# A two-block decoder on one core: redrawn step order, key fills moved into it, loads and puts reordered

### Which function is being tuned?

```python
x = _layernorm(x + _L0_attn_ref(x, L0_attn_w_attn, L0_attn_w_proj))       # linear attention
x = _layernorm(x + _L0_xattn_ref(x, ctx_1024, ctx_1024, ...))             # cross attention
x = _layernorm(x + _L0_ffn_ref(x, L0_ffn_weights, L0_ffn_scale, L0_ffn_bias))
x = _layernorm(x + _L1_attn_ref(x, L1_attn_w_qkv, ...))                   # self attention
x = _layernorm(x + _L1_xattn_ref(x, ctx_1024, ctx_1024, ...))             # cross attention
x = _layernorm(x + _L1_ffn_ref(x, L1_ffn_w_freq_real, L1_ffn_w_freq_imag, L1_ffn_bias))
```

### What was edited?

The durations by which the step order is drawn are replaced: a put takes 1.85 us to issue and a get 1.65 us, and their landing follows from the bytes at 205 GB/s behind a shared queue plus 1.5 us. `WAY` goes from 0 to 0.6, so the rank of a step includes the length of the chain that still hangs on it, and `STAGGER` from 0 to 25, which ranks sequence 0 before 1, 2 and 3; `LEAD`, `SLACK`, `START` and `FIRST` have other values. The six fills of the key tiles KM leave the front of ScalarE's program and become steps named `keys`, ordered with the others. They read the weights WL instead of the constants as a source that is scaled by zero. The constant tables are loaded in two parts, the Fourier tables later; the loads of the context go from ScalarE's queue to SyncE's, behind the weights. In a put of q or k the two copies of the high part are sent when ScalarE has made it, and the low part when VectorE has made that.

```diff
--- before.py
+++ after.py
@@ -56,15 +56,15 @@
     in_group = r[:, None] % QUAD // DH == r[None, :] // VW
     parts = {
         "ident": np.eye(P),
-        "cos": np.cos(k),
-        "sin": np.sin(k),
-        "nsin": -np.sin(k),
         "state0": in_group & (r[:, None] // QUAD % 2 == 0),
         "state1": in_group & (r[:, None] // QUAD % 2 == 1),
         "head": (r[:, None] % QUAD // DH == np.arange(J)[None, :]),
         "ones": (r[:, None] == MAX_ROWS + np.arange(TILE)[None, :]),
         "tailmask": (r[:, None] % TAIL >= P - TAIL_AT),
         "eps": EPS_DEN * (r[:, None] % HALF == DH),
+        "cos": np.cos(k),
+        "sin": np.sin(k),
+        "nsin": -np.sin(k),
         "later": -FAR * (r[:, None] > r[None, :]),
     }
     at, out = {}, []
@@ -149,6 +149,8 @@
             step[1], [("pe", .4), ("dve", .4)])
     if kind == "store":
         return [("sp", .4)]
+    if kind == "keys":
+        return [("act", 1.95)]
     if kind in ("xt", "turn"):
         return [("pe", .46), ("act", .5)]
     if kind in ("q", "k") and layer == LIN:
@@ -158,9 +160,9 @@
     if kind == "wipe":
         return [("pool", 1.2)]
     if kind in ("q", "k"):
-        return [("pe", .9), ("act", .6), ("dve", .65), ("put", 1.05), ("get", 1.4)]
+        return [("pe", .9), ("act", .6), ("dve", .65), ("put", 1.85), ("get", 1.65)]
     if kind == "kx":
-        return [("pe", .3), ("act", .3), ("dve", .3), ("put", 1.05), ("get", 1.4)]
+        return [("pe", .3), ("act", .3), ("dve", .3), ("put", 1.85), ("get", 1.65)]
     if kind == "ktok":
         return [("pe", .46), ("act", .5)]
     if kind == "v":
@@ -172,7 +174,7 @@
     if kind == "max":
         return [("pe", .26), ("dve", .6)] if layer == SELF else [("pe", .2), ("dve", .4)]
     if kind == "shift":
-        return [("pe", .46), ("act", .5), ("put", .36), ("get", .7)]
+        return [("pe", .46), ("act", .5), ("put", .45), ("get", .6)]
     if kind == "scores":
         return [("pe", .47), ("act", .92)]
     if kind == "xscores":
@@ -194,7 +196,10 @@
 
 
 ENGINE_OF = {"put": "sp", "get": "sp"}
-SETTLE = {"pe": .25, "act": .17, "dve": .14, "pool": .12, "sp": .1, "put": 2.4, "get": 2.6}
+KBYTES = {"q": 768, "k": 768, "kx": 231, "shift": 16}
+GBPS = 205.
+LATENCY = 1.5
+SETTLE = {"pe": .25, "act": .17, "dve": .14, "pool": .12, "sp": .1, "put": 5., "get": 5.}
 SCORES_KINDS = ("scores", "xscores", "lin_scores")
 VALUES_KINDS = ("values", "xvalues", "lin_values")
 
@@ -229,12 +234,14 @@
 def needs(step, n):
 
     kind, s = step[:2]
-    if kind == "prep":
+    if kind in ("prep", "keys"):
         return []
     layer = step[2] if kind != "store" else FFN1
     if n:
         if kind == "q" and layer == SELF and n == 4:
             return [(("wipe", s, SELF), 0)]
+        if kind == "xscores" and step[4] == 2:
+            return [(("prep", "ffn0"), 0), (("prep", "ffn1"), 2)]
         if kind == "state" and n == 1:
             return [(("q", s, LIN), 0)]
         return []
@@ -316,6 +323,7 @@
         units = [unit_of(x) for x in lines[-1]]
         lines.append([x for i, x in enumerate(units) if x not in units[:i]])
     preps = [("prep", n) for n in ("ffn0", "ffn1", X0, SELF, X1)]
+    preps += [("keys", c, e) for c in range(CONTEXTS) for e in range(TILE)]
     return [x for s in range(B) for x in chain_steps(s)] + preps, lines
 
 
@@ -365,6 +373,7 @@
     held = [None] * BANKS
     score_held = []
     turned, planes = [], []
+    dma_free = 0.
     left = {}
     for x in every:
         if x[0] in SCORES_KINDS:
@@ -391,7 +400,7 @@
     def ready_time(x, n):
         if n == 0 and x in before and (before[x], 0) not in end:
             return None
-        t = end[x, n - 1] if n else FIRST.get(x, FIRST.get(x[0], 0.) if x[0] == "prep" or x[2:] in ((LIN,), (X0,)) else 0.)
+        t = end[x, n - 1] if n else FIRST.get(x, FIRST.get(x[0::2], FIRST.get(x[0], 0.)))
         for y in needs(x, n):
             if y not in end:
                 return None
@@ -405,6 +414,12 @@
             if (last, 0) not in end:
                 return None
             t = max(t, end[last, 0])
+        if x[0] in ("k", "kx") and n == 4:
+            for e in range(TILE):
+                key = "keys", out.context[x[1], block_of(x[2])], e
+                if (key, 0) not in end:
+                    return None
+                t = max(t, end[key, 0])
         if claim_stage(x) is not None and n <= 1:
             c = context_for(x)
             if c is None:
@@ -445,7 +460,7 @@
 
     def rank(x, n):
 
-        return LEAD.get((x[0], n), LEAD.get(x[0], 0.)) - (PREP_LATE if x[0] == "prep" else STAGGER * x[1]) + \
+        return LEAD.get((x[0], n), LEAD.get(x[0], 0.)) - (PREP_LATE if x[0] in ("prep", "keys") else STAGGER * x[1]) + \
             WAY * length(x, n)
 
     wanted, asked = {}, {}
@@ -505,7 +520,11 @@
         out.order[e].append((x, n))
         free[e] = begin + dur
         begun[x, n] = begin
-        end[x, n] = begin + dur + SETTLE[kind]
+        if kind in ("put", "get"):
+            dma_free = max(dma_free, begin + .35) + KBYTES[x[0]] * 1.024 / GBPS
+            end[x, n] = dma_free + LATENCY
+        else:
+            end[x, n] = begin + dur + SETTLE[kind]
         todo[x] += 1
         offered.discard(x)
         if todo[x] == len(parts[x]):
@@ -522,17 +541,18 @@
 
 
 BANKS = 3
-WAY = 0
-STAGGER = 0
+WAY = 0.6
+STAGGER = 25
 IDLE = 100.
 PREP_LATE = 0.
 WIDE_LATE = 0.
-START = {"pe": 8., "act": 6., "dve": 8., "pool": 6., "sp": 9.}
-FIRST = {"xt": 11., "kx": 14., "prep": 26.}
-SLACK = {"pe": 0.1, "dve": 0.35, "act": 0.35}
-LEAD = {"max": 50, "shift": 180, "scores": -20, "xscores": -20, "lin_scores": 30, "values": 100, "xvalues": 10,
-        "lin_values": -80, "norm": 10, "turn": -20, "y": 70, "ln": -120, "xt": -20, "q": 20, "k": 60, "v": 20,
-        "kx": 110, "vx": 40, "bias": -40, "state": 120, "planes": -50, "ktok": -100}
+START = {"pe": 5., "act": 5., "dve": 5., "pool": 26., "sp": 15.}
+FIRST = {("xt", 0, LIN): 5.5, ("xt", 1, LIN): 7., ("xt", 2, LIN): 8.5, ("xt", 3, LIN): 10., ("k", LIN): 8.5,
+         ("q", LIN): 8.5, ("v", LIN): 8.5, "prep": 26., "keys": 25.}
+SLACK = {"pe": 0.1, "dve": 0.1, "act": 0.15}
+LEAD = {"shift": 40, "scores": -30, "xscores": -10, "lin_scores": -20, "values": -40, "xvalues": 160,
+        "lin_values": 80, "norm": 10, "turn": 170, "y": 60, "ln": -170, "k": 200, "v": 50, "kx": -40, "vx": -120,
+        "bias": -50, "state": 80, "planes": 50, "ktok": 30}
 
 
 PLAN = plan()
@@ -552,6 +572,8 @@
             return "heads_out"
         if kind in SCORES_KINDS:
             return "probs"
+        if kind == "keys":
+            return "keyed"
         if kind in ("q", "k", "kx"):
             return "exped" if step[2] == LIN else "hi"
         return "x_out" if kind == "ln" else "copied"
@@ -682,7 +704,6 @@
         zeroed = sem("zeroed")
         q_zeroed = sem("q_zeroed")
         cleared = sem("cleared")
-        keys_set = sem("keys_set")
         stored = sem("stored")
         dve_self = sem("dve_self")
         pool_self = sem("pool_self")
@@ -758,9 +779,11 @@
             room = flat(Z[s])
             return room[:, 0:S], room[:, S:2 * S]
 
-        NW = 24
+        NW = 25
         FIRST_USED = sorted(range(CONTEXTS), key=lambda c: [c != PLAN.context[s, 0] for s in range(B)], reverse=False)
         N_ZERO = 3
+        first = WL[:, 0:1]
+        WIDE_ROW = bass.AP(tensor=first.tensor, offset=first.offset, ap=[list(first.ap[0]), [0, T]])
         N_TABLES = 1
         N_LIN = 1
         block = ctx.enter_context(nc.Block())
@@ -768,9 +791,10 @@
         @block.sync
         def _(sp):
             row = lambda r: bass.AP(tensor=r.tensor, offset=r.offset, ap=[[0, P]] + [list(a) for a in r.ap])
-            sp.dma_start(C[:, :], const[:, 0:CONST_AT["later"][0]]).then_inc(tables_in, 16)
+            n = CONST_AT["cos"][0]
+            sp.dma_start(C[:, 0:n], const[:, 0:n]).then_inc(tables_in, 16)
+            sp.dma_start(WL[:, :], w_lin).then_inc(lin_in, 16)
             sp.dma_start(LATER, const[:, CONST_AT["later"][0]:CONST_AT["later"][1]]).then_inc(mask_in, 16)
-            sp.dma_start(WL[:, :], w_lin).then_inc(lin_in, 16)
             for dst, src in ((WX[X0][:, :, :], wx0), (BK[X0][:, :], bk0), (WLP[:, :], w_lin_proj),
                              (WQ[X0][:, :], wq0.rearrange("p a d -> p (a d)")), (BQ[X0][:, :], bq0),
                              (OB[X0][:, :], row(bx0_row[1])), (WF0[:, :], w_ffn0), (F0R[:, :, :], row(ffn0_row)),
@@ -780,6 +804,9 @@
                              (WQ[X1][:, :], wq1.rearrange("p a d -> p (a d)")), (BQ[X1][:, :], bq1), (BK[X1][:, :], bk1),
                              (OB[X1][:, :], row(bx1_row[1])), (WFR[:, :, :], w_freq), (F1R[:, :], row(ffn1_row))):
                 sp.dma_start(dst, src).then_inc(weights_in, 16)
+            sp.dma_start(C[:, n:], const[:, n:CONST_AT["later"][0]]).then_inc(weights_in, 16)
+            for s in range(B):
```

(22 more changed lines are left out.)

### What did one profiled run look like?

One profiled execution on the slowest core, in us unless ns is written; L12 is line 12 of the kernel. 1 busy time (PEld: TensorE's weight loads), 2 busy tenths in 40 slices (PEclk: granted clock), 3 DMA queues, 4 the chain that ended last, 5 costly groups with the idle time before them and its releaser, 6 DMA issues.

```text
span 727.5 us, 10995 instructions
## 1 busy us (share of the span) xinstructions
PE 632.3 (87%) x4130; PEld 349.3 (48%) x4130; DVE 379.0 (52%) x929; ACT 376.2 (52%) x555; POOL 82.9 (11%) x150
## 2 busy tenths in 40 slices
PE   1899989898999589995999669999599989997981
PEld 1577666454775234552445435445344445443531
DVE  0521336363444269862777347876298457423612
ACT  6534535535148510554645736547455756674462
POOL 6300100001002200002000300001200100000122
PEclk9999989889599975998999969999899999998995
DMA  7000221313000730006000550002400160031000
GB/s 191 1 2 3 67 48 31 88 29 91 1 5 7 199 82 2 3 13 165 1 2 3 149 138 4 3 1 77 114 27 3 46 158 4 4 84 30 5 25 19
DMA packets 30147, 34.96 MB, mean 48 GB/s; under 512 B 4368, under 2 KB 17296, under 8 KB 30096
## 3 DMA queue, kind: packets, MB, share of 16 engines
q1 hardware_dynamic: 27408, 32.90, 17.6%
q10 hardware_dynamic: 2688, 1.36, 0.6%
HBM read 18.34 MB, written 15.92 MB: 47 GB/s over the span
## 4 chain that ended last, share of the span: by engine, by line
PE 77%; DMA 7%; ACT 5%; DVE 4%; issue 3%; SPq 3%; ACTq 1%; POOL 0%; POOLq 0%
PE BANK L1254 12%; PE BANK L1256 8%; PE OTP L1309 8%; PE SC L1276 7%; PE SC L1219 5%; DMA QS<-QD 4%; PE OTP L1324 4%; PE SC L1290 4%; PE SC L1294 4%; PE OTP L1321 4%; PE BANK L1346 3%; PE OTP L1238 3%; PE SC L1214 3%; DMA QD<-OT 2%; PE BANK L1158 2%
## 5 line engine op out<-in xcount | busy, mean ns | idle before, releaser
L968 ACT ACTIVATE PR<-SC 128x1024 f32<-128x1024 f32 x192 | 190.9, 1022 | 158.8 <-PE SC L1276 95.6
L1069 DVE TENSOR_REDUCE NEG<-BANK 128x1 f32<-128x512 f32 x256 | 158.1, 683 | 52.7 <-PE BANK L1254 52.7
L1073 DVE TENSOR_REDUCE NEG<-BANK 128x2 f32<-128x308 f32 x256 | 105.8, 472 | 74.3 <-PE BANK L1256 73.8
L1254 PE MATMUL BANK<-KM,QS 120*128 120x512 f32 x256 | 106.9, 491 | 34.3 <-DMA QS<-QD 32.7
L1254 PEld LDWEIGHTS BANK<-KM,QS 120*128 120x128 f32 x256 | 48.6, 205 | 101.8 <-DVE NEG L1069 59.7
L1256 PE MATMUL BANK<-KM,QS 120*128 120x308 f32 x256 | 76.2, 378 | 17.5 <-issue 16.9
L1276 PE MATMUL SC<-QS,KM 122*128 122x512 f32 x256 | 84.6, 421 | 0.7 <-ACT PR L968 0.7
L1256 PEld LDWEIGHTS BANK<-KM,QS 120*128 120x128 f32 x256 | 46.4, 208 | 61.6 <-DVE NEG L1073 28.2
L1309 PE MATMUL OTP<-PR,VA 128*32 128x512 f32 x512 | 70.6, 624 | 3.7 <-ACT PR L968 3.7
L959 ACT ACTIVATE PR<-SC 128x1024 f32<-128x1024 f32 x32 | 32.8, 1024 | 64.8 <-PE SC L1219 64.7
L1276 PEld LDWEIGHTS SC<-QS,KM 122*128 122x128 f32 x256 | 47.2, 199 | 16.8 <-ACT PR L968 8.4
(11 more groups left out here) (122 smaller groups left out, 679.8 us busy)
## 6 DMA issues: line engine op xcount, KB each, us to landing
QD<-OT SPq DMA_DIRECT2D x36, 256.0 KB, 3.3
QS<-QD SPq DMA_DIRECT2D x48, 192.0 KB
KD<-QS SPq DMA_DIRECT2D x12, 256.0 KB, 3.0
KM<-KD SPq DMA_DIRECT2D x16, 192.0 KB
KD<-Z SPq DMA_DIRECT2D x24, 77.0 KB, 2.2
KM<-KD SPq DMA_DIRECT2D x32, 57.8 KB
X<-in_x_dram ACTq DMA_DIRECT2D x4, 256.0 KB, 6.7
out_dram<-X SPq DMA_DIRECT2D x4, 256.0 KB, 2.3
```

The source lines that it names most:

```text
L968: nc.scalar.activation(PR[:, slot, 2 * half:2 * half + 2, :], place[:, :, :], ACT.Exp, scale=SCALE)\
L1069: nc.vector.tensor_reduce(NEG[c][:, b, qt, 2 * at + u:2 * at + u + 1], bank[:, :], AX.X, ALU.max, negate=True).then_inc(sems["reduced"], 1)
L1073: nc.vector.tensor_reduce(NEG[c][:, b, qt, first:first + 2 * TILE - 1:2], bank[:, 0:TILE * S].rearrange("p (e n) -> p e n", e=TILE), AX.X, ...
L1254: ins = mm(bank[:, :], QS[c][r, at // TILE, g, t], KM[c][r, g, at % TILE, :], start=True, stop=True)
```

### How fast was the old version?

| | before |
|---|---|
| time, median of 3 runs | 728.92 us (719.64 to 734.19) |
| profiled execution | 729.27 us, span 727.5 us |
| granted TensorE clock, mean | 0.919 of full speed |
| TensorE matmul busy | 632.3 us (87%) |
| VectorE busy | 379.0 us (52%) |
| ScalarE busy | 376.2 us (52%) |
| GpSimd busy | 82.9 us (11%) |
| DMA traffic | 34.96 MB, 48 GB/s over the span |

### Faster or slower?

Run time went down by 8.3%.

The changed kernel takes 664.32 us (660.2 to 668.82). The kernel before, run beside it, has a median of 726.85 us. One of its four runs, 734.19 us, fell in a slow state of the core and is left out of the ratio, which is 0.917, 95% interval 0.907 to 0.928: 8.3%, or about 60 us, faster. The forecast was 699 us, with a range of 672 to 731 us.

A forecast was written before the change was run, and what follows sets the result against it. The prediction took TensorE to bound the kernel, busy 632.3 us of 727.5 us. Its terms, 5 + 24 + 4 + 8 less about 10 us, gave about 30 us: from 729 to 699 us, range 672 to 731 us.

The forecast's parts named there:

- the waits: TensorE's waits for q and k through DRAM: about half of the 49.6 us, 24 us, would be filled with other work.
- the start: Key fills off ScalarE's front and a shorter first load: about 8 us go, 3 us allowed for queued copies, net 5 us.
- the early high parts: In puts of q and k, high parts sent before low ones: 0.4 us per round trip, 4 us in the sum.
- The clock term: TensorE's granted clock in stretches with gaps, 0.80 and 0.73: fewer gaps should return about 8 us in all.
- New gaps: Idle time that the redrawn step order opens elsewhere: about 10 us given back, taken off the gain.
- The danger that was named: Sequences run in step, no filler left, waits grow by a third: near 745 us; slower by over 2% had chance 0.12.

### Why was the prediction wrong: the right mechanism, the waits sized by half, the start turned over?

**The main cause.** The change is about 60 us faster because the step order no longer leaves TensorE idle while q and k travel through DRAM, and because TensorE's clock no longer falls behind those gaps. The old plan allowed 7.45 us from the put of q to the first row maximum; a trip read in the trace of before took 15.0 us. The redrawn order alone, put into the old kernel with loads, puts and key fills as they were, took 666.37 us against the 664.32 us of the whole change, and TensorE's waits for these trips fell from 49.6 to 3.8 us. The old order with transfers cut to an eighth took 654.58 us, with 50.0 us less idle time. The first run shows that the order is enough; the second that the round trips are what the old order lost on, by their length or their traffic.

In the profiled runs the gain of 60.5 us is 42.9 us less idle time (95.2 to 52.3) and 17.6 us less matmul time. The forecast of about 30 us had counted 23 us of idle time (5 for the start, 24 for the waits, 4 for the early high parts, less 10) and 8 us for the clock.

**The waits were the largest term, and were sized by half.** The prediction counted 32.7 us of waits for QS and 16.9 us of stalls marked "issue" before the cross attention's maxima as one cause, 49.6 us. That reading was right: with short transfers both went. But it had only half of it filled, since four sequences share three contexts. In the changed kernel 1.8 us of waits behind KM are left. The step that failed is "about half of the 49.6 us": there was other work for nearly every gap. The sharing of contexts was a reason that no row had shown.

**The clock term was too small.** 8 us were expected. The 4130 matmuls are the same, and they were busy 632.3 us before, 614.7 us after, and 604.6 us with the order alone: 17.6 to 27.7 us. The prediction had priced one 50 us stretch with a clock of 0.73 at 13 us and then claimed 8 us for the whole kernel. The Trainium skill, page "Trainium Kernel Development and Optimization", section "Performance Expectations", calls matmul busy time a bad measure of how close a kernel is to its limit, since matmuls are pipelined. This trace agrees that it is a bad measure, here because of the clock: one set of matmuls has three busy times. So "TensorE is 87% busy" did not mean that only 13% could be had.

**New gaps were sized about right.** 10 us were taken off for gaps that the new order opens. With the order alone the waits for the round trips fell by about 46 us (49.6 to 3.8), but all idle time only by 36.5 us (95.2 to 58.7), so some 9 us came back elsewhere.

**The start, "the surest term", gave nothing.** The prediction had about 8 us go there, 5 us net. The first projection does start 11.6 us earlier, at 7.91 us instead of 19.51 (before, then after):

```profile
19.51 4.61 PE L1158 MATMUL BANK<-XT,WL 128*128 128x512 f32 x6 [8.30 <-ACT XT L898]
```

```profile
7.91 3.54 PE L1188 MATMUL BANK<-XT,WL 128*128 128x512 f32 x4 [0.64 <-ACT XT L928]
```

But VectorE's four instructions for the planes KF of the linear attention, together 1.67 us long before, now fall into GpSimd's zero fill of QS and take 11.91 us. TensorE waits 6.6 us for VectorE and goes on at a low clock: 0.62 and 0.70 between 20 and 60 us, where before had 1.00. The early start brought two engines together that had not met before. With GpSimd's fill held until the planes were made, the kernel took 651.69 us: the 12.6 us that the start should have brought, and more. The Trainium skill, page "SBUF — State Buffer", section "Who interferes with whom", says that VectorE and GpSimd share one pair of SBUF ports as an exclusive lock, held for a whole instruction. The trace agrees that VectorE was held, though not for one instruction only: one KF instruction took 10.72 us in place of 0.48 us, through all three instructions of the fill, and ended with the fill. The prediction looked only at the engine that left the critical path and not at what the earlier start would meet.

Undoing the order and keeping all the other parts took 719.65 us, a ratio of 0.998 (0.994 to 1.002) to before, so these parts, the early high parts among them, gave nothing measurable as they stood. That kernel has the same collision, with 10.1 us of waiting, so it does not price the parts by themselves. The 4 us for the early high parts were never measured alone; the 0.4 us for each trip behind them fit no row, as in the trip read before VectorE had the low part ready 1.1 us after ScalarE had the high one (328.64 and 327.53 us).

**The danger that was named came near its number by luck.** The prediction named as its danger an order that favours the longest remaining chain, so that the four sequences run in step and the 49.6 us of waits grow by a third, at 745 us. With the new ranks and the old transfer times the changed kernel took 746.44 us. But its waits for the round trips, 46.4 us, had not grown, and its sequences were not in step at the end: they are stored at 558, 626, 698 and 741 us. Against before its idle time is about the same (97.1 us for 95.2) and its matmuls are busy 14.6 us longer (646.9 for 632.3).

Old ranks with new transfer times took 719.22 us, with no such waits but with idle time and low clock in other places. In the changed kernel neither half is worth much by itself; both together are worth 55 us (719.65 to 664.32). The prediction treated the new times as the part that acts and the ranks as a risk, and did not see that each needs the other. Why the old ranks spoil the gain is known in part: 16.7 us of waits at the start against 6.6 us, 10.3 us of them behind the same held VectorE; a last sequence alone for 49 us instead of 39 us; and a clock of 0.67 instead of 0.82 in the last 60 us. The rest was not isolated, and the old ranks with new times were not tried without the collision.

### What carries over to other kernels?

Where an order is drawn before the run from assumed durations, compare the assumed length of each long step with the trace first; a round trip taken for 7.45 us that lasts 15.0 us costs up to its difference at every place where the order has nothing else to do. Price such a wait with the low clock behind it, and test times and weights of a planner together, since each alone may show nothing or a loss. When work moves earlier, look up what the other engines do in that stretch: VectorE's work on SBUF beside a long GpSimd fill cost here nearly all that the early start had won.

### What did the runs show of the hardware?

A VectorE instruction of 0.48 us (KF, 128x512, SBUF to SBUF) took 10.72 us while GpSimd filled QS with three instructions of about 3.5 us:

```profile
14.66 10.72 DVE L1081 TENSOR_SCALAR KF<-OT,C 128x512 f32<-128x512 f32 x1
```

In the changed kernel with the old step order the two met otherwise: three of the four instructions took 3.6 to 3.8 us each, about one fill instruction apiece, and the fourth, behind the fill, 0.47 us.

After that wait of 6.6 us TensorE's clock stayed at its lower level, 1.2 GHz (granted clock 0.50 from 25 to 50 us), for some 25 us, although it was busy without a break from 30 to 60 us: the same 16 matmuls took 2.01 us each time up to 46 us, and 1.09 us from 52 us on. In the chain of waits of the changed kernel (start, us, what):

```profile
29.57 2.01 PE SC L1249 x16
...
46.11 2.01 PE SC L1249 x16
...
52.47 1.09 PE SC L1249 x16
```

With the fill held, the stretch from 20 to 60 us ran at 1.00 throughout. In the profiled runs the held fill took away 7.0 us of idle time (52.3 to 45.3) and 7.9 us of matmul time (614.7 to 606.8), so the low clock cost about as much as the wait itself.
